# Vision-transformer layer: the normalised values are turned in the token bank, both query turns stand in the third quarter, and the embedding steps are spread 3-1-2-2

**Profiler page.** How to read it: one execution, slowest core, us unless ns; L and a number is a source line. 1 busy time by engine, 2 the same in 40 slices (tenths; PEclk the granted TensorE clock), 3 DMA queues, 4 the chain that set the end, 5 groups by cost and what they waited for, 6 DMA issues and landing times. The chain is left out here.

```text
span 1774.2 us, 54687 instructions
## 1 busy us (share of the span) xinstructions
PE 1657.8 (93%) x16048; PEld 1287.3 (73%) x16048; DVE 1178.4 (66%) x3481; ACT 1181.2 (67%) x2754; POOL 983.3 (55%) x1555
## 2 busy tenths in 40 slices
PE   5999999999999999999999999999999986999998
PEld 4777777777777777777777777777777755888887
DVE  1466666666666666666666666666666656888886
ACT  0377777777777777777777777777777774666665
POOL 4455555555555555555555555555555514666664
PEclk8699999999999999999999999999999996999999
DMA  8545555555454544555455555555555202333332
GB/s 172 115 106 120 119 120 119 119 118 116 116 116 116 116 116 116 116 116 116 117 119 118 119 120 118 119 119 119 119 118 119 65 5 55 91 91 91 91 91 73
DMA packets 240020, 192.73 MB, mean 109 GB/s; under 512 B 20144, under 2 KB 239664, under 8 KB 239984
## 3 DMA queue, kind: packets, MB, share of 16 engines
q1 hardware_dynamic: 239984, 192.28, 46.0%
HBM read 165.71 MB, written 25.69 MB: 108 GB/s over the span
## 5 line engine op out<-in xcount | busy, mean ns | idle before, releaser
L480 DVE TENSOR_REDUCE rmax<-bank 98x2 f32<-98x392 f32 x1024 | 529.5, 559 | 255.9 <-PE bank L620 252.0
L373 ACT ACTIVATE probs<-bank 98x392 f32<-98x392 f32 x1024 | 491.9, 494 | 215.8 <-PE bank L628 207.8
L663 PE MATMUL bank<-xstep,w_embed 96*128 96x196 f32 x2048 | 447.8, 342 | 10.5 <-ACT hT L395 7.0
L319 POOL COPY xstep<-xin 96x392 f32<-96x392 f32 x512 | 415.2, 853 | 19.9 <-DMA xin<-in_x 19.9
L620 PEld LDWEIGHTS bank<-kT,qT 64*98 64x98 f32 x2048 | 223.4, 161 | 223.7 <-issue 220.4
L620 PE MATMUL bank<-kT,qT 64*98 64x196 f32 x2048 | 310.4, 271 | 59.0 <-ACT qT L383 55.5
L663 PEld LDWEIGHTS bank<-xstep,w_embed 96*128 96x128 f32 x2048 | 340.0, 194 | 13.2 <-issue 12.9
L628 PE MATMUL bank<-qT,kT 64*98 64x196 f32 x2048 | 303.1, 271 | 2.3 <-ACT probs L373 2.3
L602 PE MATMUL bank<-probs,vpad 98*32 98x196 f32 x4096 | 276.0, 341 | 0.3 <-ACT probs L373 0.3
L628 PEld LDWEIGHTS bank<-qT,kT 64*98 64x98 f32 x2048 | 213.3, 160 | 5.2 <-ACT probs L373 3.6
L328 POOL TENSOR_SCALAR ve<-mv 98x2 f32<-98x2 f32 x128 | 24.6, 192 | 304.1 <-DVE mv L522 304.1
(11 more groups left out here) (99 smaller groups left out, 2707.5 us busy)
## 6 DMA issues: line engine op xcount, KB each, us to landing
xin<-in_x SPq DMA_DIRECT2D x384, 196.0 KB, 3.5
xin<-in_x SPq DMA_DIRECT2D x384, 189.0 KB, 3.9
h_spill<-hT SPq DMA_DIRECT2D x128, 98.0 KB, 3.0
hin<-h_spill SPq DMA_DIRECT2D x64, 196.0 KB, 2.5
out<-fin SPq DMA_DIRECT2D x64, 196.0 KB
qT<-mT SPq DMA_DIRECT2D x256, 3.1 KB
oT<-in_L_tok_w SPq DMA_DIRECT2D x1, 384.0 KB, 3.6
oT<-in_L_attn_wo SPq DMA_DIRECT2D x1, 256.0 KB, 3.1
```

Source lines behind the costliest of these rows:

```text
L319: pool.tensor_copy(xstep[a.place % 2][:, per * j:per * j + per, :], steps[:, per * j:per * j + per, :]).then_inc(stepped, 1)
L373: nc.scalar.activation(probs[u // 2 % 2][:, e::2, :], P_SC[e][0:HALF, 0:2 * TOK], ACT.Exp)\
L480: nc.vector.reduce_max(rmax[a.place % 2][:, it, first:first + 2], P_MAX[u % 2][0:HALF, 0:2 * TOK].rearrange("p (q j) -> p q j", q=2), AX.X)\
L663: i = nc.tensor.matmul(P_EMB[:, 0:TOK], w_embed[:, step, :], xstep[a.place % 2][:, step, :], start=(step == 0), stop=(step == STEP - 1))
```

**Old kernel.**

| | before |
|---|---|
| median of three runs | 1778.78 us (1778.42 to 1780.63) |
| the profiled execution, its own time | 1776.01 us |
| its span in the trace | 1774.2 us |
| TensorE matmul busy | 1657.8 us, 93% |
| VectorE busy | 1178.4 us, 66% |
| ScalarE busy | 1181.2 us, 67% |
| GpSimd busy | 983.3 us, 55% |
| TensorE busy from 500 to 700 us | 191.56 of 200 us |
| granted clock from 500 to 700 us | 1.00 |

**Task.**

```python
h = _L0_tok_ref(x, L0_tok_w, L0_tok_b, 16)         # einsum('bsk,ek->bse', patches, w) + b
h = h + _L0_attn_ref(_layernorm(h, axis=-1), ...)
h = h + _L0_ffn_ref(_layernorm(h, axis=-1), ...)
# inside _L0_attn_ref:
xg = x.reshape(b, p, h, d // h)
q = jnp.einsum('bphc,hec->bhpe', xg, wq)
k = jnp.einsum('bphc,hec->bhpe', xg, wk)
v = jnp.einsum('bphc,hec->bhpe', xg, wv)
dots = jnp.einsum('bhie,bhje->bhij', q, k) * SCALE
attn = jax.nn.softmax(dots, axis=-1)
out = jnp.einsum('bhij,bhje->bhie', attn, v)
out = out.transpose(0, 2, 1, 3).reshape(b, p, h * e)
out = jnp.einsum('bpi,di->bpd', out, wo)
mean = out.mean(axis=(0, 1))
var = out.var(axis=(0, 1))
out = (out - mean) * jax.lax.rsqrt(var + BN_EPS) * gamma + beta
return jax.nn.relu(out)
```

**Patch.** The transposes of the normalised values (yn) write to P_TOK in place of P_MIX. Both query turns stand in the third quarter, one ahead of the turn of yn and one after the embedding steps; ScalarE takes the first query copy ahead of the copy of yn, and the second after the sixth exponential. The projection stays in the fourth quarter, where it now waits for the second query copy. The eight embedding steps of an image, two in each quarter before, are spread 3, 1, 2 and 2. The tokens wait for the copy of yn of the image five before, and the first key turn for the projection's copy.

```diff
--- before.py
+++ after.py
@@ -416,13 +416,15 @@
 
                     if t.exists():
                         exp_unit(t, 4)
+                    if stacked.exists():
+                        q_part(stacked, 0)
                     if behind.exists():
                         act.wait_ge(yn_turned, behind.total(1, 1))
-                        nc.scalar.activation(ynT[:, :], P_MIX[:, 0:TOK], ACT.Copy).then_inc(ynT_ready, 1)
+                        nc.scalar.activation(ynT[:, :], P_TOK[:, 0:TOK], ACT.Copy).then_inc(ynT_ready, 1)
                     if t.exists():
                         exp_unit(t, 5)
                     if stacked.exists():
-                        q_part(stacked, 0)
+                        q_part(stacked, 1)
 
                     if t.exists():
                         exp_unit(t, 6)
@@ -432,8 +434,6 @@
                                              ACT.Copy).then_inc(o_ready, 1)
                     if t.exists():
                         exp_unit(t, 7)
-                    if stacked.exists():
-                        q_part(stacked, 1)
                     if normed.exists():
                         hi_parts(normed, xn[normed.place % 2], xn_ready, kst, k_turned, 1, khi_ready)
 
@@ -652,18 +652,17 @@
                             if t.exists():
                                 score_pair(t, u, q)
 
-                def embed(a, j):
-
-                    per = STEP // QUARTERS
-                    if j == 0:
+                def embed(a, first, count):
+
+                    if first == 0:
                         pe.wait_ge(stepped, a.total(CHUNKS, CHUNKS))
                         if a.after(1):
                             pe.wait_ge(h_ready, a.total(1, 0))
-                    for step in range(per * j, per * j + per):
+                    for step in range(first, first + count):
                         i = nc.tensor.matmul(P_EMB[:, 0:TOK], w_embed[:, step, :],
                                              xstep[a.place % 2][:, step, :], start=(step == 0),
                                              stop=(step == STEP - 1))
-                    if j == QUARTERS - 1:
+                    if first + count == STEP:
                         i.then_inc(embedded, 1)
 
                 def turn_shift(a):
@@ -691,10 +690,8 @@
                 def turn_normed(a):
 
                     pe.wait_ge(yn_ready, a.total(1, 1))
-                    if a.plus(4).exists():
-                        pe.wait_ge(kT_ready, a.plus(4).total(2, 2))
                     for it in range(2):
-                        i = nc.tensor.transpose(P_MIX[:, HALF * it:HALF * it + HALF], yn[:, it, :],
+                        i = nc.tensor.transpose(P_TOK[:, HALF * it:HALF * it + HALF], yn[:, it, :],
                                                 ident[0:HALF, 0:HALF])
                     i.then_inc(yn_turned, 1)
 
@@ -702,7 +699,7 @@
 
                     pe.wait_ge(ynT_ready, a.total(1, 1))
                     if a.plus(4).exists():
-                        pe.wait_ge(qT_ready, a.plus(4).total(2, 1))
+                        pe.wait_ge(qT_ready, a.plus(4).total(2, 2))
                     nc.tensor.matmul(P_MIX[:, 0:TOK], w_out[:, :], ynT[:, :], start=True, stop=True)\
                         .then_inc(projected, 1)
 
@@ -710,7 +707,7 @@
 
                     pe.wait_ge(h_ready, a.total(1, 1))
                     if a.plus(-5).exists():
-                        pe.wait_ge(yn_ready, a.plus(-5).total(1, 1))
+                        pe.wait_ge(ynT_ready, a.plus(-5).total(1, 1))
                     if a.plus(-3).exists():
                         pe.wait_ge(mT_ready, a.plus(-3).total(1, 1))
                     for it in range(2):
@@ -729,7 +726,7 @@
                     if shifted.exists():
                         turn_shift(shifted)
                     if fresh.exists():
-                        embed(fresh, 0)
+                        embed(fresh, 0, 3)
                     if behind.exists():
                         weigh(behind, 3)
 
@@ -738,11 +735,13 @@
                         pe.wait_ge(kst_ready, stacked.total(1, 1))
                         if stacked.after(1):
                             pe.wait_ge(qT_ready, stacked.total(2, 0))
+                        if t.plus(-2).exists():
+                            pe.wait_ge(o_ready, t.plus(-2).total(1, 1))
                         turn_stack(kst, 0, k_turned)
                     if behind.exists():
                         turn_weighted(behind)
                     if fresh.exists():
-                        embed(fresh, 1)
+                        embed(fresh, 3, 1)
                     if stacked.exists():
                         pe.wait_ge(kT_ready, stacked.total(2, 1))
                         turn_stack(kst, 1, k_turned)
@@ -752,16 +751,17 @@
                         weigh(t, 0)
 
                     both_scores(t, 2)
+                    if stacked.exists():
+                        pe.wait_ge(qst_ready, stacked.total(1, 1))
+                        pe.wait_ge(kT_ready, stacked.total(2, 2))
+                        turn_stack(qst, 0, q_turned)
                     if behind.exists():
                         turn_normed(behind)
                     if fresh.exists():
-                        embed(fresh, 2)
+                        embed(fresh, 4, 2)
                     if stacked.exists():
-                        pe.wait_ge(qst_ready, stacked.total(1, 1))
-                        pe.wait_ge(kT_ready, stacked.total(2, 2))
-                        if behind.exists():
-                            pe.wait_ge(ynT_ready, behind.total(1, 1))
-                        turn_stack(qst, 0, q_turned)
+                        pe.wait_ge(qT_ready, stacked.total(2, 1))
+                        turn_stack(qst, 1, q_turned)
                     if normed.exists():
                         tokens(normed)
                     if t.exists():
@@ -771,12 +771,7 @@
                     if behind.exists():
                         project(behind)
                     if fresh.exists():
-                        embed(fresh, 3)
-                    if stacked.exists():
-                        pe.wait_ge(qT_ready, stacked.total(2, 1))
-                        if behind.exists():
-                            pe.wait_ge(o_ready, behind.total(1, 1))
-                        turn_stack(qst, 1, q_turned)
+                        embed(fresh, 6, 2)
                     if t.exists():
                         weigh(t, 2)
```

**Outcome.** New time over old: 1.016, so slower.

The kernel after takes 1807.74 us (median of four runs, 1804.62 to 1814.75), the kernel before 1779.70 us (four runs, 1778.42 to 1782.90). The ratio is 1.016, 95% interval 1.0127 to 1.0194: the change makes the kernel 28 us slower.

What follows compares the result with a forecast made beforehand. The prediction took TensorE, nearly gapless in the 11.0 us attention period, as the bound: its 0.50 us query-copy wait goes, a new wait makes about 11.2. Over 128 images 0.18 us adds 23 us: 1802 us, range 1766 to 1826.

Steps and rivals of the forecast that it cites:

- The old wait goes: At each attention period's start, TensorE's 0.50 us wait for the second query copy disappears, at most 0.5 of 11.0 us.
- The tokens become 0.38 to 0.51 us late: Token transposes stand behind the second query turn: 0.33 us for it plus 0.05 to 0.18 waiting for the shared bank.
- The turn of the shift then waits for the query values, and this sets the period: Late tokens delay VectorE's query values, so TensorE's turn of the shift waits; lateness exceeds slack by 0.07 to 0.33 us.
- The third embedding step behind the wait costs: In the first quarter, the third embedding step comes behind the new wait ahead of the shift's turn; no separate size given.
- The size: Attention period grows from 11.0 to about 11.2 us; 0.18 us over 128 images makes 23 us, giving 1802 us.
- The direction: Whole kernel: slower, chance 0.72; faster by over 0.2% had 0.2 and within 0.2% had 0.08.
- The slack ahead of the turn of the shift: Between VectorE's last query values (615.48) and TensorE's shift turn (616.09): 0.61 us, less the hand-over 0.18 to 0.31.

**Why the prediction was right, and the step in it that was not.**

The main cause: the second query turn, put ahead of the token transposes, left them 0.30 us later in their quarter, 2.07 us behind its scores in place of 1.77. Behind the tokens come VectorE's statistics and normalised values and ScalarE's high parts of the keys; ScalarE's copy of the embedding stands behind these in ScalarE's order, and the first embedding step of the next image waits for that copy. The period grew from 10.967 to 11.161 us. With only the tokens put ahead of the second query turn it fell back to 10.990 us and the time to 1780.69 us, against 1779.70 before and 1807.74 after. There the tokens stood 1.91 us behind the scores: 0.16 of the 0.30 us came back, and the other 0.14, at a wait for ScalarE's copy of the turned yn, fitted in the 0.18 us of room that the embedding copy had before.

- **The old wait goes** was right: the scores' idle time over the run, before the change almost all of it for the second query copy (55.5 of 59.0 us), fell to 1.5.
- **The tokens become 0.38 to 0.51 us late** (0.33 for the turn put ahead of them, 0.05 to 0.18 of waiting for the bank that both turns use) was right in kind and too large: 0.30. TensorE shows no wait for that bank from 500 to 700 us. The second turn started 0.06 us behind the end of the first copy (613.76 against 613.70), where the forecast had taken a hand-over, the time from a producer's end to the start of what waits for it, of 0.3 to 0.43 from another place. The two embedding steps ahead of it took 0.56 us (613.20 to 613.76) and not the 0.68 read from the kernel before, where the turn behind them also waited for ScalarE's copy of yn, which ended at 610.63, 0.15 us ahead of that turn. That this wait made the 0.68 was not tested.
- **The turn of the shift then waits for the query values, and this sets the period** was the step that failed. The turn does wait (0.29 us, until 0.05 behind VectorE's end at 618.46), but counted from the third quarter's scores it came earlier than before, 6.41 us against 6.75. Behind it stands a wait that the forecast hadn't named: the first embedding step for the embedding copy. With that copy moved ahead of the key high parts, so that the wait for the query values was TensorE's only one, the period was 10.873 us, against 10.967 before, and the time 1774.97 us, 0.3% below the kernel before (ratio 0.9947 to 0.9992). The predicted wait by itself would have left the change a small gain.
- **The third embedding step behind the wait costs** was a minor term. With the embedding steps of the changed kernel put back to two in each quarter the period was 11.125 us against 11.161, and the 3-1-2-2 spread alone on the kernel before gave 10.997 against 10.967. It adds 0.36 us to the first quarter and takes 0.30 from the second.
- **The size**, 0.18 us a period and 1802 us, against 0.194 and 1807.74, came out close by luck, because two errors offset each other: a hand-over and a lateness taken too long made the wait for the query values look like the binding one, and a chain beside it that binds later was left out. The direction held only because this second chain starts at the same late tokens. (The forecast's own middle was 0.2 us a period; it reckoned its time with 0.18.) The slack ahead of the turn of the shift, put at 0.61 us less 0.3 to 0.43, was really 0.61 less 0.05, while the slack that mattered, between the embedding copy's end at 615.94 and the first embedding step at 616.18, was 0.24 less 0.06.
- **The rest**, some 3 us of the medians, is not in the steady period. In the profiled pair 19.4 of the 38.8 us lie outside the hundred periods, and most of these near the two ends of the phase, where TensorE is granted its lower clock for a time: from 1500 to 1520 us it was at 0.50 in the kernel after and at 1.00 before. That the 3 us of the medians lie there too is argued, not shown. The Trainium skill, "TensorE: Matmul & The Clock Gate", Part 1, states that the array runs at either 1.2 or 2.4 GHz; the 0.50 and 1.00 of this case's windows agree.

**What to carry to other kernels.**

A wait that is taken away is worth only the distance to the next ring that closes, so follow every chain that the moved work delays to its last reader, also across an engine's issue order: here it ended in a copy that needed none of the delayed data, but stood behind an instruction that did. Read the slack of each such reader from its own row before, as end of producer to start of consumer, with the hand-over of the same kind of consumer. An engine that idles in front of a late input can do a ready instruction first; one such swap shortened this period by 0.29 us.

**What the runs showed of the hardware.**

The time from a producer's recorded end to TensorE's next recorded start differs by place: 0.05 us for the turn of the shift behind VectorE (618.46 to 618.51), 0.06 for the embedding behind ScalarE (618.97 to 619.03), but 0.43 for the scores behind the query copy in the kernel before (615.12 to 615.55). The scores follow five waits in the code and the other two places two each; that this makes the difference was argued, not tested. The Trainium skill, "Perfetto Trace Analysis", "Summary: the profiler window per engine type", says that TensorE's start is recorded when it begins to fetch data and its end is an estimate. The first query turn's recorded 0.52 us, over the start of the next group 0.36 us later (612.64 to 613.00), agrees with an end that isn't the moment at which the next one can go.

The mean granted clock of one and the same kernel varies between runs, and the time with it: 0.979 or 0.967 where only the embedding steps of the kernel before were spread, for 1781 or 1792 us. A difference of 10 us in one run can thus lie outside the stretch that a change touches, as in the profiled run of 1792.40 us, whose steady period was only 0.03 us longer than before, 4 us over 128. The length of the steady period, read where the granted clock is 1.00, was the better measure here.
